# Cross-attention with three-pass projections: keys loaded straight into the block-diagonal buffer instead of through a staging buffer and DVE copies

**Profiler page.** The page is one execution under the profiler, slowest core; times in us unless marked ns, Lnnn a source line. Parts: engine busy times, 40 slices in busy tenths (PEclk is TensorE's granted clock), DMA queues, the critical chain, the costliest instruction groups (busy, mean ns, idle before and its releaser), DMA issues.

```text
span 2171.3 us, 58659 instructions
## 1 busy us (share of the span) xinstructions
PE 2117.1 (98%) x21536; PEld 1799.5 (83%) x21536; DVE 1283.0 (59%) x2727; ACT 1028.9 (47%) x4735; POOL 685.8 (32%) x793
## 2 busy tenths in 40 slices
PE   6999879999999999999999999999999999999998
PEld 5888668888888888888888888888888888888886
DVE  7333356566666666666666666666666666666642
ACT  3222145555555555455455555455555545554551
POOL 2000123333333333333333333333333333333331
PEclk9999989999999999999999999999999999999999
DMA  7333323334443334334333344443343343343421
GB/s 248 121 112 130 106 70 83 97 93 102 106 106 99 98 99 103 93 98 106 84 100 102 87 101 106 106 101 98 99 103 95 94 106 90 93 106 89 100 59 54
DMA packets 187220, 219.61 MB, mean 101 GB/s; under 512 B 51632, under 2 KB 115120, under 8 KB 187184
## 3 DMA queue, kind: packets, MB, share of 16 engines
q1 hardware_dynamic: 178544, 198.13, 35.9%
q10 hardware_dynamic: 8640, 20.98, 2.5%
HBM read 132.00 MB, written 54.53 MB: 86 GB/s over the span
## 4 chain that ended last, share of the span: by engine, by line
PE 85%; DVE 1%; SPq 0%; ACT 0%; issue 0%; DMA 0%; POOL 0%; ACTq 0%; DVEq 0%; POOLq 0%
PE bank L38 22%; PE bank L40 21%; PE bank L39 21%; PE bank L956 12%; PE bank L976 9%; SPq L652 0%; ACT prob L895 0%; DMA x_in<-in_x 0%; DVE o_s L801 0%; DVE x_stats L129 0%; POOL prob L718 0%; DVE x_in L757 0%; DMA x_n<-x_in 0%; POOL x_rstd L147 0%; DVE neg_max L779 0%
## 5 line engine op out<-in xcount | busy, mean ns | idle before, releaser
L718 POOL TENSOR_TENSOR prob<-prob,recip 128x308 f32<-128x308 f32 x512 | 385.6, 764 | 1136.0 <-DVE recip L794 1136.0
L895 ACT ACTIVATE prob<-bank,neg_max 128x77 f32<-128x77 f32 x2048 | 633.8, 338 | 194.6 <-DVE neg_max L779 194.5
L882 ACT ACTIVATE q_s<-bank,bq_c 128x512 f32<-128x512 f32 x256 | 176.0, 688 | 713.5 <-PE bank L40 684.3
L895 ACT ACTIVATION_READ_ACCUMULATOR prob<-bank,neg_max 128x1 f32 x2048 | 444.3, 217 | 0.0
L779 DVE TENSOR_REDUCE neg_max<-bank 128x4 f32<-128x308 f32 x512 | 238.1, 476 | 312.9 <-PE bank L956 304.4
L38 PE MATMUL bank<-wo_s,o_s 128*128 128x512 f32 x1024 | 420.9, 411 | 1.4 <-DVE o_s L801 1.4
L38 PE MATMUL bank<-x_s,wq_s 128*128 128x512 f32 x1024 | 409.3, 400 | 7.3 <-POOL x_s L168 7.0
L39 PE MATMUL bank<-x_s,wq_s 128*128 128x512 f32 x1024 | 401.1, 392 | 0.0
L40 PE MATMUL bank<-x_s,wq_s 128*128 128x512 f32 x1024 | 400.3, 391 | 0.0
L40 PE MATMUL bank<-wo_s,o_s 128*128 128x512 f32 x1024 | 400.2, 391 | 0.0
L39 PE MATMUL bank<-wo_s,o_s 128*128 128x512 f32 x1024 | 398.9, 390 | 0.0
(11 more groups left out here) (79 smaller groups left out, 1950.3 us busy)
## 6 DMA issues: line engine op xcount, KB each, us to landing
v_r<-v_scratch SPq DMA_DIRECT2D x128, 256.0 KB
x_bo<-in_x SPq DMA_DIRECT2D x32, 1024.0 KB, 5.8
out<-o_out SPq DMA_DIRECT2D x128, 256.0 KB, 2.1
x_in<-in_x SPq DMA_DIRECT2D x124, 256.0 KB, 4.2
x_n<-x_in SPq DMA_DIRECT2D x496, 64.0 KB, 2.1
v_scratch<-v_st ACTq DMA_DIRECT2D x20, 512.0 KB, 3.8
k_scratch<-k_st ACTq DMA_DIRECT2D x40, 256.0 KB, 2.0
k_in<-k_scratch SPq DMA_DIRECT2D x32, 308.0 KB, 3.2
```

The lines of the kernel that those rows point to most:

```text
L718: pool.tensor_tensor(pr, pr, rc[:, :, None].to_broadcast([P, 4, KEYS]), ALU.mult).then_inc(probs_ready, 1)
L882: nc.scalar.activation(q_s[:, p % 2, :].rearrange("d (t q i) -> d q t i", t=QT, q=QUADS), ps_proj[p % 2][:, :].rearrange("d (q t i) -> d q ...
L895: last = nc.scalar.activation(prob[:, p % 2, t, a, 0:KEYS], ps_s[h][:, n * KEYS:(n + 1) * KEYS], ACT.Exp, bias=neg_max[:, p % 2, t, a:a + ...
```

**Timings so far.**

| | before |
|---|---|
| median time | 2174.33 us (2173.8 to 2175.26) |
| profiled execution: time, span | 2173.24 us, 2171.3 us |
| mean granted TensorE clock | 0.992 |
| TensorE busy | 2117.1 us, 98% |
| DVE busy | 1283.0 us, 59% |
| ScalarE busy | 1028.9 us, 47% |
| GpSimd busy | 685.8 us, 32% |
| loads of `k_in` | 32, 308.0 KB each, median 3.2 us from issue to landing |

**Computes.**

```python
xs = layernorm(state, ln_gamma, ln_beta)            # (32, 512, 512)
xc = layernorm(context, ln_gamma, ln_beta)          # (32, 77, 512)
q = split_heads(xs @ Wq + bq)
k = split_heads(xc @ Wk + bk)
v = split_heads(xc @ Wv + bv)
attn = softmax(einsum('bhqd,bhkd->bhqk', q, k) / 8)
o = einsum('bhqk,bhkd->bhqd', attn, v)              # heads side by side: (32, 512, 1024)
return o @ Wo + bo + state
```

**Patch.**

`k_in` and the copies on DVE go. SyncE loads the keys from `k_scratch` into the two diagonal blocks of `k_s` itself: two transfers (one for each head of a pair) for the first two pairs, two for the other six, so four for each batch instead of one. What the copies waited for (the scores that last read the buffer) SyncE now waits for, in its own program order, and TensorE waits for the landing of the transfers instead of the copies. The first transfers stand at the head of SyncE's part of the second block, behind the zeroing of `k_s`. `sums` and `recip` move into the buffers that live for the whole kernel.

```diff
-    KEY_PITCH = 84
...
-        k_in = sb(whole, "k_in", [P, PAIRS, KEY_PITCH])
+        sums = sb(whole, "sums", [P, 2, QT, 2])
+        recip = sb(whole, "recip", [P, 2, QT, 2])
...
             for s in range(2):
-                sp.wait_ge(k_stored[s], 16 * (PAIRS // 2))
-            load_keys(sp, g, 0)
-            for s in range(2):
                 sp.wait_ge(k_stored[s], 16 * (PAIRS // 2) * GROUPS)
...
+            def load_keys(key, part):
+
+                pairs = slice(0, KEYS_EARLY) if part == 0 else slice(KEYS_EARLY, PAIRS)
+                for a in range(2):
+                    rows, cols = slice(a * DH, (a + 1) * DH), slice(a * KEYS, (a + 1) * KEYS)
+                    sp.dma_start(k_s[rows, pairs, cols],
+                                 k_dram[pairs, rows, bass.ds(key, KEYS)].rearrange("m p c -> p m c")).then_inc(keys_loaded[part], 16)
...
             def batch(b, past, last):
+                if past == 0:
+                    sp.wait_ge(keys_zeroed, 1)
+                    load_keys(0, 0)
+                this_key = offset(sp, b * KEYS)
                 if not last:
                     next_rows, next_key = [offset(sp, b * S + (S + q * P)) for q in range(QUADS)], offset(sp, b * KEYS + KEYS)
...
                     load_v(0, (KB - 1) * SQ)
+                if past >= 1:
+                    sp.wait_ge(scores_ready, 2 * PAIRS * b)
+                load_keys(this_key, 1)
                 if past >= 2:
                     store_out(b - 2, [2, 3], {t: offset(sp, b * S + (t * P - 2 * S)) for t in (2, 3)})
                 if past >= 1:
                     load_residual(offset(sp, b * S - S))
                 if not last:
-                    sp.wait_ge(keys_ready, 4 * b + 4)
-                    load_keys(sp, g, next_key)
+                    sp.wait_ge(scores_ready, 2 * (PAIRS * b + KEYS_EARLY))
+                    load_keys(next_key, 0)
...
-            def copy_keys(b, part, used):
-
-                pairs = slice(0, KEYS_EARLY) if part == 0 else slice(KEYS_EARLY, PAIRS)
-                for a in range(2):
-                    rows, cols = slice(a * DH, (a + 1) * DH), slice(a * KEYS, (a + 1) * KEYS)
-                    dve.wait_ge(k_loaded, 16 * (b + 1))
-                    if used is not None:
-                        dve.wait_ge(scores_ready, used)
-                    nc.vector.tensor_copy(k_s[rows, pairs, cols], k_in[rows, pairs, 0:KEYS]).then_inc(keys_ready, 1)
...
-            dve.wait_ge(keys_zeroed, 1)
-            copy_keys(0, 0, None)
...
-                    if p == 1:
-                        copy_keys(b, 1, 2 * PAIRS * b if past else None)
...
-                    if p == 5 and not last:
-                        copy_keys(b + 1, 0, 2 * (PAIRS * b + KEYS_EARLY))
...
                 if p == 0:
-                    pe.wait_ge(keys_ready, 4 * b + 2)
+                    pe.wait_ge(keys_loaded[0], 32 * b + 32)
                 if p == KEYS_EARLY:
-                    pe.wait_ge(keys_ready, 4 * b + 4)
+                    pe.wait_ge(keys_loaded[1], 32 * b + 32)
```

More of the change, by code:

```diff
@@ L109, in build_kernel @@
         xT_ready = sem("xT_ready")
-        k_loaded = sem("k_loaded")
         x_rounded = sem("x_rounded")
@@ L117, in build_kernel @@
         attend(nc, sem, sb, banks, locals())
-def load_keys(sp, g, key):
-    sp.dma_start(g["k_in"][:, :, 0:g["KEYS"]], g["k_dram"][:, :, bass.ds(key, g["KEYS"])].rearrange("m p c -> p m c")).then_inc(g["k_loaded"], 16)
 def x_statistics(nc, dve, g, b, tiles):
@@ L565, in attend @@
     x, bo, out, k_dram, v_dram = g["x"], g["bo"], g["out"], g["k_dram"], g["v_dram"]
-    x_in, x_n, k_in, k_loaded = g["x_in"], g["x_n"], g["k_in"], g["k_loaded"]
+    x_in, x_n, sums, recip = g["x_in"], g["x_n"], g["sums"], g["recip"]
     x_loaded, x_normed, xT_ready = g["x_loaded"], g["x_normed"], g["xT_ready"]
@@ L593, in attend @@
         neg_max = sb(st, "neg_max", [P, 2, QT, 2])
-        sums = sb(st, "sums", [P, 2, QT, 2])
-        recip = sb(st, "recip", [P, 2, QT, 2])
         ps_proj = [banks[0], banks[1]]
@@ L608, in attend @@
         residual_ready = sem("residual_ready")
-        keys_ready = sem("keys_ready")
+        keys_loaded = [sem("keys_loaded0"), sem("keys_loaded1")]
         q_ready = sem("q_ready")
```

**Outcome.** Change in run time: +0.16%.

| | before | after |
|---|---|---|
| median time | 2174.52 us (2171.57 to 2176.8, 20 runs) | 2177.84 us (2175.87 to 2180.37, 20 runs) |
| profiled span | 2171.3 us | 2175.9 us |
| mean granted TensorE clock | 0.992 | 0.991 |
| TensorE busy | 2117.1 us | 2118.8 us |
| DVE busy | 1283.0 us | 1244.1 us |

The ratio is 1.0016, with a 95% interval of 1.0009 to 1.0023: 2 to 5 us slower, although DVE works 38.9 us less.

The account below looks back on a forecast made before the run. The prediction took TensorE to bound the kernel, busy for all 1660 us from 400 to 2060 us. It summed 2174.33 + 2.0 (late loads of x) - 0.5 (DVE's copies) = 2175.8 us, range 2172.5 to 2179.0.

Parts of the forecast that it names:

- the sum: Whole kernel: 2174.33 plus 2.0 for the late loads of x minus 0.5 for DVE's copies gives 2175.8 us.
- way to a slower kernel: Second block's start: longer TensorE idle keeps its clock at half another 5 us, 2.5 us more, 2179 us; slower: chance 0.12.
- Steady state: From 400 to 2060 us: TensorE is always busy, so taking 40.7 us of copies from DVE gives nothing back.
- The shift by 2 us: Second block's start: loads of x begin near 262.0 instead of 260.03 us, shifting statistics, maxima, exponentials and scores about 2 us.
- The gain from DVE: First batches: DVE loses about 1.3 us of key copies in each, perhaps half of it counting; 0.5 us off.
- no new wait of TensorE: Later batches: keys of pairs 2 to 7 asked for about three steps early, pairs 0 and 1 most of a batch.

**Why the prediction was right, and where it was short.**

The forecast was no change, 2175.8 us with 2172.5 to 2179.0; measured were 2177.84 us, a ratio of 1.0016 (1.0009 to 1.0023). The change cost 3.3 us by the medians where the sum had 1.5; the time lies nearer to the 2179 us of the prediction's way to a slower kernel than to its own sum.

**Main cause.** The loss lies at the head of the second block: two key transfers, behind the zeroing of their buffer, stand ahead of the loads of x, so that the statistics of x, the maxima behind them on DVE, the exponentials and TensorE's second scores come about 1.8 us later (16.43 us after the block's first matmul instead of 14.59). With only these loads of x put ahead of the key transfers, the changed kernel fell from 2179.08 to 2173.58 us on the same chip, 0.9996 (0.9987 to 1.0006) of the kernel before. The traces show it at the first matmul of batch 1's projections, which came 49.56 us after the block's first matmul in the changed kernel and 47.39 us after it with x first (the blocks' first matmuls lie at 259.52 and 259.22 us). In the kernel before it was 49.71 us: the late x takes back what batch 0 has gained without the copies. Timeline, the changed kernel and then with x first:

```profile
309.08 0.77 PE L38 MATMUL bank<-x_s,wq_s 128*128 128x512 f32 x1 [3.91 <-POOL x_s L162]
```
```profile
306.61 0.76 PE L38 MATMUL bank<-x_s,wq_s 128*128 128x512 f32 x1 [3.92 <-POOL x_s L162]
```

And in the kernel before, loads of x made late by other means, with second scores 3.1 us later, cost 3.7 us, a ratio of 1.0018 (1.0009 to 1.0027).

**Steady state: right.** The prediction said that taking 40.7 us from DVE gives nothing in the loop, because TensorE is busy for all of the 1660 us from 400 to 2060 us. It is again after the change, at a clock of 1.00 in both, while DVE's busy time in there fell from 1047.33 to 1014.12 us.

**The shift by 2 us: right, and of the right size.** The prediction let the loads of x wait for the zeroing of the key buffer and for the issue of two key transfers, 0.9 us, and start near 262.0 us; it was 262.10. That this agrees to 0.1 us is in part luck: the two issues took 1.35 us, and the block itself began 0.5 us earlier. The statistics came 1.35 us later by the trace's clock and 1.84 us later by the block's.

**The gain from DVE: larger than forecast at one place.** Half a microsecond was counted for the key copies that DVE no longer makes in the first batches. TensorE's wait for the exponentials near 303 us fell from 5.52 to 4.59 us, 0.93 us; it was 4.58 to 4.60 us in all five traces without the copies, and 5.51 to 5.52 us in all three with them.

**What the sum left out: the clock, and how waits replace each other.** The trace after does not show the 1.8 us as a plain sum. At the first matmul of batch 1's projections, 49.6 us after the block's first one (49.7 before), the shift is made up: by DVE's 0.93 us, and by a stretch at half clock (0.50 of full speed, 1.2 GHz) ahead of the second scores that now lies more on TensorE's idle time, so that TensorE works 3.0 us at half clock there instead of 5.4. This need not come out so: in the trace of the changed kernel with only the keys of pairs 2 to 7 put later in batch 1, whose head is the same, that stretch lasted to 284.4 us, and batch 1's projections began after 51.2 us. In the trace after, the loss shows behind it, between 320 and 345 us. This stretch in the kernel before, the changed kernel, the changed kernel as it ran beside the experiments, and that kernel with x first (us, busy time and count of PE, PEld, DVE, ACT, POOL, then PEclk, DMA share, GB/s):

```profile
320.00:345.00 25.00, 22.29 (x443) 18.84 (x424) 17.19 (x37) 13.21 (x59) 10.36 (x12) 0.93 0.30 65
```
```profile
320.00:345.00 25.00, 20.57 (x377) 17.08 (x364) 14.88 (x34) 13.19 (x58) 8.31 (x11) 0.86 0.37 89
```
```profile
320.00:345.00 25.00, 20.30 (x392) 16.76 (x376) 14.05 (x32) 12.76 (x57) 7.03 (x9) 0.80 0.35 84
```
```profile
320.00:345.00 25.00, 21.76 (x329) 18.44 (x330) 16.46 (x31) 14.46 (x64) 9.50 (x11) 0.93 0.31 61
```

TensorE stands still for 2.7, 4.4, 4.7 and 3.2 us of it. The clock takes at most 25 x 0.07 = 1.8, 25 x 0.14 = 3.5, 25 x 0.20 = 5.0 and 1.8 us, idle time at half clock included. In the changed kernel the half clock set in at 323.4 us, during the wait of 3.11 us, and lasted to 330.2 us, so that this wait cost more than its own length. Not every wait does: with only the residual late in the kernel before, waits of 1.82, 1.11 and 1.29 us in the same place went with a clock of 1.00 from 320 to 345 us. The prediction priced the clock only as its way to a slower kernel, 2.5 us more and 2179 us; it put that at 275 to 280 us, where the clock was 0.60 after the change and 0.50 before, and it came some 45 us later.

**A new wait that was not seen.** The prediction saw no new wait of TensorE for the keys of the later batches. TensorE indeed never waits for those keys themselves there, but the order of the transfers brought a new wait in batch 1. There the keys of six pairs are loaded ahead of the residual, the data queue is still 95% busy when the packet of the instruction queue comes, 3.0 us behind the first product of batch 1's first weighing of values instead of 0.1 us, and TensorE waits 3.11 us instead of 0.26 us inside that weighing. The Trainium skill, "Runtime: NRT & Kernel Launch", section "Instruction fetch mechanics", states that a sequencer fills its instruction memory in blocks of 16 KiB over a DMA queue of its own, and that this is mostly hidden; the trace agrees on the size (25 packets, 0.41 MB on that queue, 16.4 KB each) and shows a place where it isn't hidden. But this wait is not the main cause: with only the load of the residual made later in the kernel before, it grew to 1.82 us and the time was 0.9999 (0.9990 to 1.0008), while the next weighing waited 1.11 us less for the step before it; and in the changed kernel with x already first, where it is 2.91 us, the ratio was 0.9996, and loading the keys later as well, which takes it away, moved the ratio to 0.9993 only.

**What stays open.** The two costs do not add. Taking the late instruction block away (the keys of pairs 2 to 7 later in batch 1) gave back 3.0 us while x was late (2176.09 against 2179.08 us on one chip), and 0.0003 of the time, 0.6 us, with x first. Putting x first gave back 5.5 us with the late block and 0.0015 of the time, 3.3 us, without it. The 0.6 and the 3.3 us are differences between two chips, with intervals that overlap. So the head is the larger part either way, and the late block is seen clearly only beside it. Why they work together so is not shown; that a wait weighs more where the half clock falls into it, as above, is an argument from single traces. Nor can the runs tell how much of the 5.5 us is the shift itself and how much is clock behind it. Of the 4.6 us between the profiled spans before and after, 2.1 us are there by the turning of batch 4's x on DVE (460.01 and 462.09 us) and 1.7 us lie behind that of batch 31's, where the eight traces vary between 135.6 and 137.3 us with no order by kernel; so the cost is taken from the medians and not from the two spans.

**What to carry to other kernels.**

A buffer and copies taken from an engine with slack bring nothing where another engine is busy all the time; look then at what the new order of a DMA queue does to the few places where that engine waits, which are the head and the first turns of the loop. In one program order, put first the load whose chain is longest (here x: statistics, maxima, exponentials), and behind it the one that has slack: the first scores could wait for their keys 3.9 us longer, 8.2 instead of 4.3 us after the block's first matmul, at no cost that the runs show. Before pricing a wait that goes or comes, read which wait would end the same stretch in its place.

**What the runs showed of the hardware.**

TensorE's instructions come in blocks over a queue that the profile lists by itself (`q8 instruction`), and such a block can come late when the data queue is full. In all eight traces the one packet of that queue near batch 1's first weighing of values started as the data queue was running empty or just behind that: 0.0 to 0.8 us after it had last been over 90% busy, in steps of 0.2 us. It lay up to 0.1 us ahead of the weighing's first product in the two kernels with the keys later, and 3.0 us behind it in the changed kernel. In the six traces in which TensorE stopped after 134 products it went on 2.3 to 2.6 us behind the start of that packet, wherever the packet lay (319.6 to 321.9 us); in the two in which the packet came ahead of the first product it did not stop. When the block was asked for, the traces do not show.

In these traces the granted clock went to half around the end of a wait of TensorE and stayed there while it worked again: in the changed kernel from 323.4 to 330.2 us, with a wait of 3.11 us that ended at 324.07 us; in the kernel before from 331.2 to 334.6 us, with one of 2.22 us that ended at 329.89 us. Waits of 1.82, 1.11 and 1.29 us in the same place, with the residual late in the kernel before, brought none.
